# Expert weights of a mixture of experts: low parts in halves, bias rows by rank, late loads issued by ScalarE

### What does this kernel compute?

```python
def _L1_cond_ref(x, w):            # causal depthwise convolution, K = 16 taps
    return jax.lax.conv_general_dilated(x, w, window_strides=(1,), padding=[(K - 1, 0)],
        dimension_numbers=('NHC', 'HIO', 'NHC'), feature_group_count=C)

def _L1_ffn_ref(x, Wr, We, be):    # x: 16 x 256 x 512, Wr: 512 x 8, We: 8 x 512 x 512, be: 8 x 512
    logits = jnp.einsum('bsd,de->bse', x, Wr)
    w, sel = jax.lax.top_k(logits, 2)
    w = jax.nn.softmax(w, axis=-1)
    E = We.shape[0]
    gate = jnp.einsum('bsk,bske->bse', w, jax.nn.one_hot(sel, E, dtype=w.dtype))
    out = jnp.zeros(x.shape[:2] + (We.shape[2],), dtype=x.dtype)
    for e in range(E):
        out = out + gate[..., e:e + 1] * (jnp.einsum('bsd,df->bsf', x, We[e]) + be[e])
    return out

x = x + ffn(cond(x))
x = x + _L1_ffn_ref(_L1_cond_ref(x, cond[:, None, :]), Wr, We, be)
```

### What does the change do?

Five things are changed together. (1) `low` handles half of the weight rows in each of two slots, 6 and 7 of every eight, in place of all in slot 5; `high` moves from slot 3 to slot 5 of every eight. (2) The bias rows are no longer loaded in one transfer of 2 MB by expert; each rank's row is loaded (256 KB, broadcast over the partitions) with that rank's weights, and VectorE indexes it by rank. (3) The weights of ranks 2 to 7, with their bias rows, are issued by ScalarE behind its scaling in slots 1 to 4 of every eight, in place of SyncE; each rank's number is read into a register there. (4) SyncE issues the first store of z's second half ahead of rank 1's weights. (5) LATE goes from 2 to 3, so the third slot's rows are gathered early when all of them are of z's first half, and the flags for this are computed earlier.

```diff
--- before.py
+++ after.py
@@ -67,7 +67,7 @@
     UZ = 7
     ZW = D + 2
     ZP = D + 8
-    LATE = 2
+    LATE = 3
     IL = 56
     PITCH = B * (S + OB)
     SPLIT = [0, 8, 12, 16]
...
@@ -433,6 +431,14 @@
             return nc.values_load_multi_w_load_instructions(
                 entries, engines=[engine], min_val=least, max_val=most,
                 skip_runtime_bounds_check_because="VectorE has kept the table's entries within these bounds")[1]
+
+        def load_expert(queue, r, expert, k):
+
+            signal = w_in[1][r % (E // 2)]
+            if k == 0:
+                queue.dma_start(BEB[:, r, :], be[bass.ds(expert, 1), :].broadcast_to([P, D])).then_inc(signal, 16)
+            rows = We[bass.ds(expert, 1), :, :].rearrange("o (j k a) d -> k (o a) j d", j=NJ, k=KD)
+            queue.dma_start(WRAW[r][:, k, :], rows[k]).then_inc(signal, 16)
 
         def over_slots(slot, load=None):
 
@@ -672,30 +678,22 @@
             sp.wait_ge(bd_zero_v, 4)
             sp.wait_ge(bd_in[1], 16 * NJ)
             load_bd(4)
-            def load_expert(r, k):
-
-                if r >= E // 2 and k == 0:
-                    sp.wait_ge(wh_done, r - E // 2 + 1)
-                rows = We[bass.ds(of_rank[r], 1), :, :].rearrange("o (j k a) d -> k (o a) j d", j=NJ, k=KD)
-                sp.dma_start(WRAW[r][:, k, :], rows[k]).then_inc(w_in[1][r % (E // 2)], 16)
-
             for part in range(3):
                 sp.wait_ge(z_done, SPLIT[part + 1])
                 if part == 2:
                     sp.wait_ge(gates_in, 1)
                 store_z(sp, 0, part)
             sp.wait_ge(z_out[0], 48)
-            sp.dma_start(BEB[:].rearrange("p e d -> p (e d)"), bass.AP(be.tensor, 0, [[0, P], [1, E * D]])).then_inc(be_in, 16)
             sp.wait_ge(slots_done, 1)
-            of_rank = [sp.value_load(PERM[0:1, r:r + 1], min_val=0, max_val=E - 1) for r in range(E)]
+            of_rank = [sp.value_load(PERM[0:1, r:r + 1], min_val=0, max_val=E - 1) for r in range(2)]
             for k in range(KD):
-                load_expert(0, k)
-            sp.wait_ge(conv_done, NG + 7)
-            for k in range(KD):
-                load_expert(1, k)
+                load_expert(sp, 0, of_rank[0], k)
             sp.sem_inc(z_out[1], 1)
             sp.wait_ge(z_done, NG + SPLIT[1])
             store_z(sp, 1, 0)
+            sp.wait_ge(conv_done, NG + 7)
+            for k in range(KD):
+                load_expert(sp, 1, of_rank[1], k)
             sp.wait_ge(slots_done, 2)
             halves = [sp.value_load(FLAG[0:1, m:m + 1], min_val=1, max_val=49) for m in range(LATE)]
             for half in halves:
@@ -713,13 +711,6 @@
                     for j, count in enumerate(counts):
                         sp.wait_ge(y_out[j], count)
                 sp.sem_inc(rows_free, 1)
-                r, k = (m + 15) // E, (m + 15) % E
-                if m == 1:
-                    sp.wait_ge(conv_done, 2 * NG)
-                    sp.wait_ge(tab_done, NK // CC)
-                    sp.wait_ge(z_out[1], 49)
-                if 2 <= r < E and k < KD:
-                    load_expert(r, k)
 
             over_slots(rows_of)
 
@@ -939,17 +930,17 @@
             pool.affine_select(out=TRI[:], in_=TRI[:], compare_op=ALU.is_ge, fill=0.0, base=0,
                                pattern=[[-1, P]], channel_multiplier=1).then_inc(route_p, 1)
 
-            pool.memset(STEP[:], float(E)).then_inc(route_p, 1)
+            pool.memset(STEP[:], 1.0).then_inc(route_p, 1)
             pool.wait_ge(route_p, 7)
-            pool.memset(STEP[:, 0:1], -4.0 * E)
-            pool.memset(STEP[:, 3:4], -3.0 * E)
-            pool.memset(STEP[:, 4:5], -4.0 * E)
-            pool.memset(STEP[:, 5:6], 2.0 * E)
-            pool.memset(STEP[:, 6:7], -1.0 * E)
+            pool.memset(STEP[:, 0:1], -4.0)
+            pool.memset(STEP[:, 3:4], -3.0)
+            pool.memset(STEP[:, 4:5], -4.0)
+            pool.memset(STEP[:, 5:6], 2.0)
+            pool.memset(STEP[:, 6:7], -1.0)
             pool.memset(STEP[:, 7:8], 0.0).then_inc(route_p, 1)
 
             pool.wait_ge(ext_in, 48)
-            pool.wait_ge(slots_done, 3)
+            pool.wait_ge(slots_done, 4)
 
             def gather(m):
 
@@ -965,7 +956,7 @@
             def scatter(m):
 
                 if m == 0:
-                    pool.wait_ge(slots_done, 4)
+                    pool.wait_ge(slots_done, 5)
                 pool.wait_ge(ys_done, m + 1)
                 pool.wait_ge(rows_free, m + 1)
                 pool.indirect_dma_start(x1_d, bass.IndirectOffsetOnAxis(IDS[:, m:m + 1].bitcast(U32), 0), YS[m % UN][:], None,
@@ -1260,7 +1251,7 @@
 
             def high(e):
 
-                act.wait_ge(w_in[1][e % (E // 2)], 16 + 16 * KD * (1 + 2 * e // E))
+                act.wait_ge(w_in[1][e % (E // 2)], 16 + 16 * (KD + 1) * (1 + 2 * e // E))
                 nc.scalar.copy(W2[:, where[e], 0], WRAW[e][:]).then_inc(wh_done, 1)
 
             copy_x1t(NT - 2)
@@ -1293,7 +1284,7 @@
             act.wait_ge(gates_in, 2)
             act.wait_ge(z_done, 2 * NG)
             store_z(nc.scalar, 1, 2)
-            high(1)
+            of_rank = {}
 
             def z_high(m, i):
                 t = i % 2
@@ -1304,16 +1295,34 @@
 
             z_high(0, 0)
 
+            def load_rank(r, parts):
+
+                if r == 2:
+                    act.wait_ge(conv_done, 2 * NG)
+                    act.wait_ge(tab_done, NK // CC)
+                if r == 2:
+                    act.wait_ge(z_out[1], 49)
+                if r >= E // 2:
+                    act.wait_ge(wh_done, r - E // 2 + 1)
+                if r not in of_rank:
+                    act.wait_ge(slots_done, 1)
+                    of_rank[r] = nc.scalar.value_load(PERM[0:1, r:r + 1], min_val=0, max_val=E - 1)
+                for k in parts:
+                    load_expert(nc.scalar, r, of_rank[r], k)
+
             def slot(m, i, _):
                 if m + 1 < MT and m + 1 != LATE:
                     z_high(m + 1, (i + 1) % UN)
-                if (m + 5) % E == 0 and m + 5 >= 2 * E and m + 5 < E * E:
-                    high((m + 5) // E)
+                if (m + 3) % E == 0 and m + 3 < E * E:
+                    high((m + 3) // E)
                 act.wait_ge(bank_read, m + 1)
                 act.wait_ge(gate_done, m + 1)
                 nc.scalar.activation(YS[i][:], YS[i][:], ACT.Copy, scale=SG2[i][:]).then_inc(ys_done, 1)
                 if m + 1 == LATE:
                     z_high(m + 1, (i + 1) % UN)
+                r, k = (m + 15) // E, (m + 15) % E
+                if 2 <= r < E and k < KD:
+                    load_rank(r, [k])
 
             over_slots(slot)
 
@@ -1634,10 +1643,13 @@
                 i.then_inc(route_v, 1)
                 dve.wait_ge(route_v, step[0])
 
-            def low(e):
+            def low(e, first, end):
 
                 dve.wait_ge(wh_done, e + 1)
-                nc.vector.tensor_tensor(W2[:, where[e], 1], WRAW[e][:], W2[:, where[e], 0].bitcast(F32), ALU.subtract).then_inc(w_low, 1)
+                i = nc.vector.tensor_tensor(W2[:, where[e], 1, first:end], WRAW[e][:, first:end], W2[:, where[e], 0, first:end].bitcast(F32),
+                                            ALU.subtract)
+                if end == KD:
+                    i.then_inc(w_low, 1)
 
             dve.wait_ge(route_p, 5)
             v(nc.vector.tensor_copy(CAND[:], IOE[:].bitcast(I32)))
@@ -1719,11 +1731,6 @@
             v(nc.vector.tensor_tensor(ISRT[0:1], ISR[0:1], inner(IOE[:, 0, :], 1), ALU.mult))
             v(nc.vector.tensor_reduce(PERMN[0:1, :], ISRT[0:1], AX.X, ALU.add))
             nc.vector.tensor_scalar(PERM[:], PERMN[0:1, :], float(E), None, ALU.add).then_inc(slots_done, 1)
-            dve.wait_ge(route_p, 8)
-            v(nc.vector.memset(CODE[0:1, E - 1:E], 0.0))
-            v(nc.vector.tensor_tensor(CODE[0:1, 0:E - 1], PERMN[0:1, 1:E], PERMN[0:1, 0:E - 1], ALU.subtract))
-            v(nc.vector.tensor_tensor(CODE[0:1, :], CODE[0:1, :], STEP[:], ALU.add))
-            v(nc.vector.tensor_scalar(CODE0[0:1, 0:1], PERMN[0:1, 0:1], float(E * where[0] + E), None, ALU.add))
             v(nc.vector.tensor_tensor(ISRT[:], ISR[:], inner(TE), ALU.mult))
             v(nc.vector.tensor_reduce(TER[:], ISRT[:], AX.X, ALU.add))
             v(nc.vector.tensor_tensor_scan(END, MROW[:, 0, 1:E + 1], TER[:], 0.0, ALU.mult, ALU.add))
@@ -1751,17 +1758,19 @@
                 nc.vector.tensor_tensor(AOH[h][:], ION[:], columns(SLB, q, P), ALU.is_equal).then_inc(oh_done, 1)
                 if q in (1, 2):
                     counts_by_rank(4 * q - 4)
+                    if q == 1:
+                        v(nc.vector.tensor_scalar(HTOP[0:1, 0:UN], IOSF[0:1, 1:UN + 1], float(P), CBYR[0:1, 0, OB - 1:OB], ALU.mult, ALU.is_gt))
+                        nc.vector.tensor_scalar(FLAG[:], HTOP[0:1, 0:UN], 48.0, 1.0, ALU.mult, ALU.add).then_inc(slots_done, 1)
                     counts_by_rank(4 * q - 2)
 
```

(29 more changed lines are left out.)

### What did one profiled run look like?

How to read it: one execution, slowest core, us unless ns; L and a number is a source line. 1 busy time by engine, 2 the same in 40 slices (tenths; PEclk the granted TensorE clock), 3 DMA queues, 4 the chain that set the end, 5 groups by cost and what they waited for, 6 DMA issues and landing times.

```text
span 795.6 us, 13666 instructions
## 1 busy us (share of the span) xinstructions
PE 734.0 (92%) x3888; PEld 484.5 (61%) x3888; DVE 525.2 (66%) x784; ACT 457.2 (57%) x743; POOL 500.8 (63%) x761
## 2 busy tenths in 40 slices
PE   7288999999999999999999699987999999999994
PEld 3032455555555555655555489985787778777883
DVE  1798788888888888478876234882455555555442
ACT  2877878877877877477777223561344344344331
POOL 1385787877787787568751420014588888888883
PEclk9579999999999999899999898997999999999997
DMA  9997356779777567467576465798798989888883
GB/s 343 402 334 218 87 109 158 142 147 157 146 148 147 138 140 150 87 129 156 119 135 115 83 120 156 195 253 188 149 189 171 195 197 206 179 179 157 161 158 47
DMA packets 232251, 133.09 MB, mean 167 GB/s; under 512 B 181010, under 2 KB 197394, under 8 KB 231026
## 3 DMA queue, kind: packets, MB, share of 16 engines
q1 hardware_dynamic: 211650, 93.98, 49.7%
q0 software_dynamic: 15904, 35.48, 23.6%
q10 hardware_dynamic: 4624, 2.77, 1.9%
HBM read 75.49 MB, written 37.82 MB: 142 GB/s over the span
## 4 chain that ended last, share of the span: by engine, by line
PE 81%; DMA 5%; SPq 4%; DVE 3%; ACT 3%; issue 2%; POOL 1%; POOLq 0%; ACTq 0%; DVEq 0%
PE PS L2180 24%; PE PS L1966 14%; PE PS L1983 13%; PE PS L1996 13%; PE PS L2053 5%; PE PS L2162 3%; PE PS L2020 3%; SPq L558 3%; DMA stage<-in_w1T 2%; PE PS L2029 2%; PE PS L2011 2%; DMA X<-in_x 1%; DMA ZR<-z_scratch,IDG 1%; ACT JUNKW L993 1%; DVE ZL L1803 1%
## 5 line engine op out<-in xcount | busy, mean ns | idle before, releaser
L2180 PE MATMUL PS<-W,ZH 128*128 x568 | 185.1, 407 | 10.1 <-DVE ZL L1803 10.1
L962 POOL DMA_INDIRECT ZR<-z_scratch,IDG x71 | 80.7, 1137 | 94.3 <-DVE IDG L1772 61.6
L1314 ACT ACTIVATE YS<-YS,SG 128x512 f32<-128x512 f32 x71 | 51.4, 724 | 149.6 <-DVE YS L1823 149.6
L971 POOL DMA_INDIRECT out_x<-YS,IDS x71 | 112.7, 1587 | 33.6 <-ACT YS L1314 20.2
L1966 PE MATMUL PS<-W,QyT 128*128 128x512 bf16 x512 | 124.5, 387 | 1.0 <-ACT QyT L1062 0.5
L1983 PE MATMUL PS<-W,QyT 128*128 128x512 bf16 x512 | 123.6, 386 | 1.8 <-DVE W L1352 1.8
L2180 PEld LDWEIGHTS PS<-W,ZH 128*128 128x128 f32 x568 | 103.5, 192 | 31.1 <-issue 12.6
L1996 PE MATMUL PS<-W,QT 128*128 128x512 bf16 x512 | 116.0, 380 | 0.0
L2180 PE MATMUL PS<-W,ZL 128*128 x284 | 113.1, 398 | 0.0
L1803 DVE TENSOR_TENSOR ZL<-PS,ZH 128x512 fp32r<-128x512 f32 x71 | 49.1, 692 | 90.4 <-ACT ZH L1303 90.4
L1090 ACT ACTIVATE SG<-PS,sm 128x1024 f32<-128x1024 f32 x64 | 71.4, 1116 | 59.5 <-PE PS L1966 58.9
(11 more groups left out here) (289 smaller groups left out, 1137.0 us busy)
## 6 DMA issues: line engine op xcount, KB each, us to landing
X<-in_x SPq DMA_DIRECT2D x8, 1024.0 KB, 7.6
out_x<-X SPq DMA_DIRECT2D x32, 256.0 KB, 2.5
WRAW<-in_We SPq DMA_DIRECT2D x32, 256.0 KB, 5.4
ST<-out_x SPq DMA_DIRECT2D x28, 256.0 KB, 4.2
XR<-in_x SPq DMA_DIRECT2D x24, 256.0 KB, 4.4
stage<-in_w1T SPq DMA_DIRECT2D x4, 1024.0 KB, 14.9
stage<-in_w2T SPq DMA_DIRECT2D x4, 1024.0 KB, 11.3
stage<-in_w3T SPq DMA_DIRECT2D x4, 1024.0 KB, 18.3
```

The source lines that it names most:

```text
L962: pool.indirect_dma_start(ZR[m % UZ][:, 0:ZW].bitcast(I32), None, z_d, bass.IndirectOffsetOnAxis(IDG[:, m:m + 1].bitcast(U32), 0)) \
L971: pool.indirect_dma_start(x1_d, bass.IndirectOffsetOnAxis(IDS[:, m:m + 1].bitcast(U32), 0), YS[m % UN][:], None, bounds_check=TOK - 1, oob ...
L2180: x = nc.tensor.matmul(bank[i], zz[i % 2][:, k, :], W2[:, bass.ds(q, 1), part, k, :].rearrange("p o d -> p (o d)"), start=(k == 0 and n == ...
```

### How long did it take before?

| what | value |
|---|---|
| time, median of 3 runs | 795.35 us (794.32 to 800.81) |
| the profiled execution's own time, and its span | 797.35 us, 795.6 us |
| TensorE busy over the span | 734.0 us (92%) |
| TensorE busy in 620 to 660 us | 37.89 of 40 us |
| VectorE, ScalarE, GpSimd busy in 620 to 660 us | 22.22, 16.17, 32.82 us |
| share of the 16 DMA engines in 620 to 660 us | 0.90 |
| `low` of one expert (VectorE) | 2.28 us |
| `high` of one expert (ScalarE) | 1.90 us |
| SyncE's issue of one weight load | 0.54 us |
| bias rows (2 MB): issued, landed after | 509.65 us, 7.1 us |
| z, second half: three stores issued | 521.35, 526.17, 534.41 us |
| first gather of z rows: issued (GpSimd) | 530.53 us |
| end of the chain: last matmul group starts | 776.66 us |

### What was expected?

TensorE was taken as the expert stage's limit, 3.18 us a slot, with a loop of VectorE and ScalarE almost as slow. 795.4 + 2 + 10 - 2 = 805, taken down a little to 804 us, range 794.5 to 811.

### Faster or slower?

New time over old: 1.0092, so slower.

The changed kernel takes 803.03 us (median; 800.24 to 806.82) where the kernel before takes 796.37 us (median; 793.60 to 800.81). The ratio is 1.0092, 95% interval 1.0079 to 1.0106: about 7 us slower. The profiled execution took 802.91 us with a span of 801.1 us.

What follows compares the result with a forecast made beforehand.

Steps and rivals of the forecast that it cites:

- the front: Before the expert stage's first slots, around the first gather of z rows: 2 us gained, as the 2 MB bias load is gone.
- The low part in two adjacent halves: Slots 6 and 7 of every eight: TensorE waits 1.6 us per expert for the second half; seven times 0.3 more, +2 us.
- The late loads on ScalarE: ScalarE issuing 24 late weight loads and six bias rows between scaling and high part of z: 1.7 per expert, +10 us.
- a plain issue: ScalarE issuing one load of weights alone, between scaling and high part of z: estimated 0.7 us, a loss of 0.2.
- bias slots: Slots where ScalarE also reads the expert's number into a register and loads its bias row: 1.6 us, a loss of 1.1.
- LATE, the first slot that waits for all of z: Third slot needs no wait any more, but the same exposed hand-over moves to the fourth: 0 us.
- The rival: Halves and issues fit idle gaps, giving 9 us back; first gather lands 3.5 us sooner: 783 us; faster by over 1%: 0.07.

### Why was the prediction right, with two terms that missed?

The prediction was 804 us, range 794.5 to 811, with slower by over 1% at 52% and within 1% at 41%. Measured were 803.03 us against 796.37, 0.92% slower with an interval of 0.79 to 1.06%: on the border of those two, and just on the side that had been given the smaller chance. The direction and the two costs were right. That the time came out within 1 us is partly luck: the loads were charged 5 us too much, the front was credited with 2 us that did not come, the halves cost a little more than forecast, the sum was taken down by 1 us, and it started from 795.4 us where the kernel before measured 796.37 over more runs.

**Main cause.** The expert stage turns in a loop: VectorE's bias add, ScalarE's scaling, ScalarE's high part of z, VectorE's low part of z. TensorE's slot is 3.19 us, and the loop is only 0.36 to 0.46 us shorter: VectorE waits 0.36 us for TensorE in a plain slot, and a slot in which the loop caught up ran in 2.73 us. That both engines are idle for a good part of it does not help. The change put work into that loop in more slots. With the late loads back on SyncE and the low part whole again, the rest as changed, the kernel took 792.00 us where the kernel before took 793.00 (ratio 0.9998, interval 0.9985 to 1.0010), so these two carry the whole loss, 0.94% or 7.5 us. The traces show 7.9 us. Which part is whose depends on the order in which they are undone, since both use up the same slack: the loads first, 5.2 us are theirs and 2.7 the halves'; the halves first, 1.3 are theirs and 6.6 the loads'.

**The low part in two adjacent halves: forecast +2 us over the whole low part, measured +2.4 to +2.8 with the loads on SyncE (+1.3 beside ScalarE's loads).** The prediction said that two halves in a row do not recover and that TensorE then waits for the second half itself, 1.6 us per expert where the whole low part cost 1.3. The mechanism held, and so did the slack of 0.45 us that it reckoned with, though its row showed 0.36 us of idle time: 3.19 less 2.73 is 0.46. Measured: a group of eight slots with halves and no loads takes 27.20 us, with the low part whole 26.85 and with neither 25.53, so 1.67 against 1.32 us, seven times 0.35. TensorE's waits show it by name: seven waits for the low weights, 10.4 us in sum. The same halves with one slot between them, and the second one ending a slot earlier, cost 0.45 us a pair, so the halving itself is not what costs. Of the 1.67 us about 0.92 is the loop, which has no slot to catch up in between the two, and about 0.75 TensorE's wait for the second half: the slot behind that half took 3.48 us where 2.73 is what the loop alone takes. This split is an estimate from those rows; no run separated the two.

**The late loads on ScalarE: forecast +10 us, measured +5.2 to +6.6 in the traces (3.5 to 6.2 by the ratios).** This is the term that was mis-sized, and in one respect the step was wrong: the prediction took a plain issue, estimated at 0.7 us, as time added to the loop and charged 0.2 us for each after the slack. In the trace such an issue takes 0.55 us, starts 0.14 us after the scaling has started and runs beneath it; the scaling alone takes 0.72 us. The loop grows by 0.16 us, within its slack, and the slots with plain issues keep the pitch of 3.19 us. They are not free everywhere: where the low part stands in the same slot there is no slack left, and the bias adds lie 5.12 us apart in place of 4.95. The row that the prediction used, a store of z of 0.52 us, stood behind an operation that had ended, so it could not show the overlap. The slot with register load, bias row and weights was forecast at 1.1 us and lost 1.03 (the five groups, 141.50 us, less 136.34 with the loads on SyncE, over five). It came five times and not six, as that of the third-largest expert falls into the front of the expert stage, where ScalarE has time: the stretch from slot 0 to 3 took 12.71 us with it and 12.70 with the loads on SyncE. Of the 1.03 us, 0.6 on average is the register load: with the six expert numbers read ahead of the slots the five groups took 3.0 us less, 0.6 to 0.95 us in each of four and nothing in the fifth, where one weights' issue took 1.16 us in place of 0.56. By time that kernel was not clearly faster (799.85 us against 793.40, ratio 1.0084, interval 1.0059 to 1.0110), since the six loads, 6.1 us in a row, held up the first high part of z by 2.1 us.

**The front: forecast -2 us, measured about 0.** The prediction noted that the bias rows' 2 MB had landed before the first gather of z rows and that the second expert's weights took their place, and still gave the front 2 us, with no row behind it. Those 2 MB had landed by 516.75 us, 14 us ahead of that gather's issue. From the gather's issue to TensorE's transposes it was 9.35 us in the kernel before and 10.2 us in the changed one, but 7.2 to 8.8 us in six other kernels with these loads and stores, so one profile of each does not say whether the gather gained. The time does: with both costs undone and the new order of loads and stores, the later LATE and the shorter table code kept, the kernel took 0.2 us less than the kernel before by the ratio (0.9998), with an interval of about 1 us to either side, which excludes the 2 us for these parts together. Whether one of them gained and another lost was not tested. The Trainium skill says on the page "DMA: Bandwidth & Descriptors", section "Issuing engines are not separate DMA queues", that transfers started by different engines run on the same 16 DMA engines and interleave, and that starting them on several engines saves only the sequencer's time. The runs agree with the first part as far as they go: with the same bytes in the same slots issued by SyncE the stage was 5.2 us shorter in the trace, and TensorE's five waits behind ScalarE's bias slots were gone. Of the second part they show the other side: SyncE's time was saved, but ScalarE's, which is in the loop, was spent in its place.

**LATE, the first slot that waits for all of z.** The prediction gave 0 for moving it from the third slot to the fourth, as one hand-over is exposed at either value. The changed kernel's profile was 2 us shorter from the first to the fourth bias add (12.71 against 14.69 us), which looks like a gain. It is the clock: in the kernel before, TensorE's granted clock fell to 1.2 GHz (0.5 of 2.4 GHz) for 3.4 us behind the 2.06 us wait of that hand-over; at half speed that is 1.7 of the 2 us. With only LATE put back to 2 it did not fall (12.81 us), and in the kernel with the expert numbers read early and LATE at 3 it did (14.50 us). By time an effect of LATE stays open: with LATE put back to 2 the ratio was 1.0111, with overlapping intervals. The Trainium skill's page "TensorE: Matmul & The Clock Gate", section "What's actually happening", says that the window in which activity is watched is free-running and does not start with the kernel; the runs fit that, as the same 2 us wait was followed by either clock.

**The rival.** The way to the other side had been that halves and issues fit the idle gaps, 783 us. VectorE has 1.26 us idle between bias add and low part of z in every slot, but at a point of the loop where the half was not placed. Whether it would fit there was not tested. The plain issues did fit where the slack was free; the adjacent halves and the bias slots did not.

### What carries over to other kernels?

Before splitting a long operation over slots or moving work to an idle engine, add up the loop that the engines form from one slot to the next: the loop's slack is what may be added (0.36 to 0.46 us here, although VectorE is busy for only 22 of 40 us), and two additions in adjacent slots add up, while a free slot between them lets the loop recover. Let what is made ahead end before the engine that needs it gets there. A DMA issue behind a running operation of the same engine may be nearly free while there is slack, and a register load from SBUF may not be: put it where the engine waits anyway, and count how long all of them take in a row. One profile in which a stretch is 2 us shorter proves little where the clock can fall in it; compare that stretch over several kernels.

### What did the runs show of the hardware?

- ScalarE's DMA issue of 0.55 us overlapped its running scaling of 0.72 us and added 0.16 us to the time from the start of the scaling to the next operation (0.79 against 0.63 us). A weights' issue right behind a bias row's took 0.92 to 1.39 us in four of 30 cases and 0.56 to 0.65 in the others; the cause is open.
- Reading six numbers from SBUF into ScalarE's registers took 6.1 us in a row: four reads of 0.90 to 1.01 us and two of 0.28, with small register instructions between them. In a slot, one such load put off the issue behind it by 0.77 us (0.91 less 0.14).
- The same wait of about 2 us of TensorE was followed by 3.4 us at 1.2 GHz in two of the eight profiles and by full clock in six.
- Costs in one loop do not simply add when they are undone one at a time: low part alone gave back 1.3 us, loads alone 3.5, both 7.5 (by the ratios, each uncertain by about 1.6 us). The traces show why for the first: the whole low part cost 5.12 us between bias adds beside ScalarE's issues and 4.95 without them.
